# Expert rows filled with pad values ahead of the scatter, weights of the middle tiles copied by VectorE

**Trace summary.** The page is one execution under the profiler, slowest core; times in us unless marked ns, Lnnn a source line. Parts: engine busy times, 40 slices in busy tenths (PEclk is TensorE's granted clock), DMA queues, the critical chain, the costliest instruction groups (busy, mean ns, idle before and its releaser), DMA issues.

```text
span 238.1 us, 4747 instructions
## 1 busy us (share of the span) xinstructions
PE 191.9 (81%) x1532; PEld 149.8 (63%) x1532; DVE 117.5 (49%) x451; ACT 109.4 (46%) x269; POOL 93.6 (39%) x116
## 2 busy tenths in 40 slices
PE   6999974996999996998989997542977788699920
PEld 3962323995999985666768666331866677599810
DVE  1945935233233278788988597876732222011000
ACT  3434885453544666222334737518433334355410
POOL 4000037773450373730000006751546527277770
PEclk9999996799999999999999979955699979999995
DMA  7992315298384672210101002135246766522220
GB/s 180 367 390 71 91 55 220 74 302 321 132 205 151 225 172 78 55 36 1 47 0 44 3 0 78 57 123 182 64 121 155 160 149 151 67 40 34 24 12 7
DMA packets 25343, 27.65 MB, mean 116 GB/s; under 512 B 3656, under 2 KB 20168, under 8 KB 25320
## 3 DMA queue, kind: packets, MB, share of 16 engines
q1 hardware_dynamic: 16672, 20.69, 25.6%
q0 software_dynamic: 5072, 4.68, 11.9%
q10 hardware_dynamic: 3576, 2.00, 3.2%
HBM read 11.13 MB, written 7.24 MB: 77 GB/s over the span
## 4 chain that ended last, share of the span: by engine, by line
PE 42%; DVE 16%; DMA 12%; SPq 10%; issue 7%; ACT 4%; POOL 4%; POOLq 1%; DVEq 1%; ACTq 0%
PE bank L1164 11%; PE bank L1102 4%; DMA ring<-table 3%; SPq L311 3%; POOL w1f L396 3%; PE bank L1151 2%; PE bank L1152 2%; PE bank L1153 2%; PE bank L1097 2%; DMA x<-x_in 2%; PE bank L1228 2%; PE bank L1229 2%; PE bank L1230 2%; SPq L313 2%; PE bank L1122 2%
## 5 line engine op out<-in xcount | busy, mean ns | idle before, releaser
L421 POOL DMA_INDIRECT out<-ybuf,ringX x23 | 36.1, 1569 | 24.7 <-ACT ybuf L489 18.8
L1164 PE MATMUL bank<-ring,act 128*128 128x128 f32 x304 | 44.7, 291 | 0.0
L859 DVE TENSOR_TENSOR xl<-bank,xh 128x128 f16<-128x128 f32 x46 | 13.1, 290 | 63.8 <-ACT xh L461 63.5
L389 POOL DMA_INDIRECT ringX<-rows,idx x23 | 22.6, 983 | 42.1 <-DMA rows<-xn 28.9
L1164 PEld LDWEIGHTS bank<-ring,act 128*128 128x128 f32 x304 | 37.5, 194 | 2.6
L414 POOL DMA_INDIRECT rows<-pay,pos x16 | 15.6, 972 | 51.3 <-DVE pay L725 47.0
L467 ACT ACTIVATE act<-bank 128x512 f32<-128x512 f32 x46 | 27.5, 597 | 17.8 <-PE bank L1153 15.0
L1151 PE MATMUL bank<-xh,ring 128*128 128x128 f16 x152 | 31.2, 237 | 2.9 <-DMA ring<-table 1.9
L1152 PE MATMUL bank<-xl,ring 128*128 128x128 f16 x152 | 31.2, 236 | 0.0
L1153 PE MATMUL bank<-xh,ring 128*128 128x128 f16 x152 | 31.2, 236 | 0.0
L461 ACT CAST xh<-bank 128x128 f16<-128x128 f32 x46 | 12.0, 265 | 39.5 <-PE bank L1139 39.5
(11 more groups left out here) (223 smaller groups left out, 395.8 us busy)
## 6 DMA issues: line engine op xcount, KB each, us to landing
ring<-table SPq DMA_DIRECT2D x18, 512.0 KB
w1f<-w_in SPq DMA_DIRECT2D x4, 512.0 KB, 7.4
table<-w_in SPq DMA_DIRECT2D x4, 512.0 KB, 10.6
ringX<-rows SPq DMA_DIRECT2D x23, 65.0 KB, 1.9
sorted_y<-ybuf ACTq DMA_DIRECT2D x7, 192.0 KB, 3.8
x<-x_in SPq DMA_DIRECT2D x4, 256.0 KB, 5.3
rows<-xn SPq DMA_DIRECT2D x4, 256.0 KB, 2.3
out<-x SPq DMA_DIRECT2D x4, 256.0 KB, 2.3
```

Source lines behind the costliest of these rows:

```text
L389: nc.gpsimd.indirect_dma_start(out=ringX[:, n % RX, 0:D], out_offset=None, in_=rows0, in_offset=bass.IndirectOffsetOnAxis(ap=idx[:, n:n + ...
L421: nc.gpsimd.indirect_dma_start(out=out, out_offset=bass.IndirectOffsetOnAxis(ap=ringX[:, n % RX, D:D + 1].bitcast(U32), axis=0), in_=ybuf[ ...
L1164: last = nc.tensor.matmul(o, act[:, n % RING, c * P:(c + 1) * P], weights_of(n)[1][:, c * P:(c + 1) * P], start=False, stop=(c == HC - 1))
```

**Timings so far.**

| | before |
|---|---|
| median of 3 runs | 243.28 us (242.62 to 243.37) |
| profiled execution, its time | 239.93 us |
| profiled execution, its span | 238.1 us |
| mean granted TensorE clock | 0.923 |
| TensorE matmuls busy | 191.9 us (81%) |
| VectorE busy | 117.5 us (49%) |
| ScalarE busy | 109.4 us (46%) |
| GpSimd busy | 93.6 us (39%) |
| the big hardware queue (q1) | 20.69 MB, 25.6% of 16 DMA engines' span |
| VectorE's weight copies (line 868, half of each copy) | 20, mean 444 ns |
| GpSimd's gather back of the first block (line 396) | 16, from 80.4 us, the last from 102.9 us, 2.6 us to land |
| GpSimd's final adds (line 421) | 23, mean 1,569 ns |

**Computes.**

```python
x = x + 0.5 * ffn(layernorm(x), ...)      # x: 2048 tokens (8 sequences of 256) of width 128
x = x + attention(layernorm(x), ...)      # linear attention with a 5-tap convolution of v
x = x + 0.5 * ffn(layernorm(x), ...)

def ffn(x, Wr, br, W1, b1, W2, b2):       # 8 experts, 128 -> 512 -> 128, one expert per token
    router_probs = softmax(x @ Wr + br)
    top_probs = max(router_probs)
    top_idx = argmax(router_probs)
    h = gelu(einsum('bsd,edh->bseh', x, W1) + b1, approximate=False)
    expert_out = einsum('bseh,ehd->bsed', h, W2) + b2
    return expert_out[top_idx] * top_probs
```

**Modification.** The regions of `rows1` lose their extra 128 rows. During attention, after the first block's results are gathered back, SyncE fills all eight regions and the spare rows behind them with pad rows, four rows (2,080 bytes) a descriptor; GpSimd waits for that before its first scatter, and the eight pad writes between the row loads are gone. VectorE copies the weights of all middle tiles, so SyncE loads none of them. The last group's scales and choice stand ahead of VectorE's first copies, two of which move behind the first turned tiles; ScalarE takes the exponentials of that group ahead of its payload, with the table asked for earlier. TensorE gets 12 matmuls on a spare tile around the last ranks. VectorE weighs group 0 before it places it.

```diff
-REGION = TOKENS + P
+REGION = TOKENS
+PADROWS = 4
...
-        padrow, padtab = sb("padrow", [P, PAY]), sb("padtab", [P, EXPERTS], I32)
+        padrow = sb("padrow", [P, PADROWS, PAY])
...
         def copied(n):
-            return n == 0 or n % 2 == 1
+            return n == 0 or n % 2 == 1 or n >= NT + EARLY
...
 # SyncE's queue
             sp.wait_ge(pads_set, 1)
-            sp.dma_start(rows1[PADBASE:ROWS1, :].rearrange("(b p) w -> p b w", p=P), padrow[:, None, :].to_broadcast([P, EXPERTS, PAY])
-                         ).then_inc(spare_rows, 16)
-
-            def write_pads(e):
-
-                r = sp.value_load(padtab[0:1, e:e + 1], min_val=0, max_val=PADBASE)
-                sp.dma_start(rows1[bass.ds(r, P), :], padrow[:]).then_inc(padded, 16)
+            for t in range(NB // 2, NB):
+                sp.wait_ge(back_done[t], 16)
+            flat = padrow[:].rearrange("p k w -> p (k w)")
+            for c in range(4):
+                sp.dma_start(rows1[0:PADBASE, :].rearrange("(e c p k) w -> c p e (k w)", e=EXPERTS, c=4, k=PADROWS)[c],
+                             flat[:, None, :].to_broadcast([P, EXPERTS, PADROWS * PAY])).then_inc(cleared, 16)
+            sp.dma_start(rows1[PADBASE:ROWS1, :].rearrange("(b p k) w -> p b (k w)", p=P, k=PADROWS),
+                         flat[:, None, :].to_broadcast([P, 2, PADROWS * PAY])).then_inc(cleared, 16)
...
             sp.wait_ge(tables_ready, 3)
-            sp.wait_ge(padtab_ready, 1)
-            sp.wait_ge(spare_rows, 16)
             sp.wait_ge(scattered[2], 16 * 4)
-            for i in range(EARLY, FIXED):
-                load_rows(NT + i)
-                load_weights(NT + i)
-                if i - EARLY >= FIXED - EARLY - EXPERTS:
-                    write_pads(i - FIXED + EXPERTS)
-            sp.wait_ge(padded, 16 * EXPERTS)
-            for i in range(FIXED, NT):
+            for i in range(EARLY, NT):
+                if i == FIXED:
+                    sp.wait_ge(fixed_ready, 1)
                 load_rows(NT + i)
...
 # GpSimd, before the scatters of the second routing
+            pool.wait_ge(cleared, 16 * 5)
...
 # ScalarE, before the second expert phase
             raw_copy(7, 3, 5)
+            nc.scalar.activation(spare[:, 6:7], eps[:], ACT.Exp)
+            probability(3, 12, 4, ld1)
             payload(2)
-            probability(3, 12, 4, ld1)
...
 # VectorE
             def first_copies(f):
                 v.wait_ge(tables_ready, f + 1)
-                for i in range(3):
-                    copy_weights(f * NT + i)
+                copy_weights(f * NT)

             def first_tiles(f):
                 n0 = f * NT
                 for i in range(3):
                     turned_low(n0 + i)
-                    if i:
-                        copy_weights(n0 + i + 2)
+                    copy_weights(n0 + i + 1)
+                copy_weights(n0 + 4)
...
             early_tiles()
-            first_copies(1)
             scales(U_F1 + 2, 2)
             choose(3, *GROUPS1[2], 2, ld1, hot1[2])
+            first_copies(1)
             place1(2)
...
 # TensorE
+            def keep_busy(count):
+                for _ in range(count):
+                    nc.tensor.matmul(bank[4][:], warm[:, 0:P], warm[:], start=True, stop=True)
...
             logits_of_group(2)
+            keep_busy(8)
             ranks(3, GROUPS1[2][1], hot1[2])
+            keep_busy(4)
```

More of the change, by code:

```diff
@@ L119, in program @@
         warm = sb("warm", [P, HIDDEN], F16)
-        spare = sb("spare", [P, 1])
+        spare = sb("spare", [P, 8])
         iota16, negid16 = ch[:, H_IOTA:H_IOTA + P], ch[:, H_NEGID:H_NEGID + P]
@@ L221, in program @@
         pay_ready, pos1_ready = sem("pay_ready"), sem("pos1_ready")
-        spare_rows, padded, padtab_ready = sem("spare_rows"), sem("padded"), sem("padtab_ready")
+        cleared, fixed_ready = sem("cleared"), sem("fixed_ready")
         scattered = [sem(f"scattered{g}") for g in range(3)]
@@ L252, in copied, with copies_up_to @@
         def copied(n):
-            return n == 0 or n % 2 == 1
+            return n == 0 or n % 2 == 1 or n >= NT + EARLY
+        def copies_up_to(n):
+            return (min(n, NT + EARLY - 1) + 1) // 2 + 1 + max(0, n - NT - EARLY + 1)
         def fixed(n):
@@ L269, in wait_weights @@
             if copied(n):
-                eng.wait_ge(w_copied, (n + 1) // 2 + 1)
+                eng.wait_ge(w_copied, copies_up_to(n))
             else:
@@ L379, in _ @@
             pool.wait_ge(pool_step, 1)
-            nc.gpsimd.memset(padrow[:, D:D + 1].bitcast(I32), TOKENS).then_inc(pads_set, 1)
+            nc.gpsimd.memset(padrow[:, :, D:D + 1].bitcast(I32), TOKENS).then_inc(pads_set, 1)
             pool.wait_ge(head_loaded, 16)
@@ L572, in _ @@
             sc.wait_ge(warm_set, 2)
-            nc.scalar.activation(spare[:], eps[:], ACT.Sqrt)
+            nc.scalar.activation(spare[:, 0:1], eps[:], ACT.Sqrt)
             sc.wait_ge(wr_centred, 1)
@@ L607, in _ @@
             probability(0, 0, NB, ld0)
-            nc.scalar.activation(spare[:], eps[:], ACT.Gelu)
+            nc.scalar.activation(spare[:, 1:2], eps[:], ACT.Gelu)
             def first_norms(i):
@@ L614, in first_norms @@
                 if i == NT - 3:
-                    nc.scalar.activation(spare[:], eps[:], ACT.Sqrt)
+                    nc.scalar.activation(spare[:, 2:3], eps[:], ACT.Sqrt)
                 if i == NT - 2:
@@ L645, in _ @@
             spread(2)
+            nc.scalar.activation(spare[:, 3:4], eps[:], ACT.Exp)
             payload(0)
@@ L648, in _ @@
             gates(3)
-            nc.scalar.activation(spare[:], eps[:], ACT.Sqrt)
+            nc.scalar.activation(spare[:, 4:5], eps[:], ACT.Sqrt)
             deviations(U_F1 + 1)
@@ L654, in _ @@
             probability(2, 8, 4, ld1)
-            nc.scalar.activation(spare[:], eps[:], ACT.Sqrt)
+            nc.scalar.activation(spare[:, 5:6], eps[:], ACT.Sqrt)
             deviations(U_F1 + 2)
             raw_copy(7, 3, 5)
+            nc.scalar.activation(spare[:, 6:7], eps[:], ACT.Exp)
+            probability(3, 12, 4, ld1)
             payload(2)
-            probability(3, 12, 4, ld1)
-            nc.scalar.activation(spare[:], eps[:], ACT.Gelu)
+            nc.scalar.activation(spare[:, 7:8], eps[:], ACT.Gelu)
             experts(1)
@@ L819, in fixed_rows @@
                 link(nc.vector.tensor_tensor(take[:], take[:], early[:], ALU.add))
-                nc.vector.tensor_tensor(rowtab[:, FIXED:NT], take[:], base, ALU.add)
-                nc.vector.tensor_copy(padtab[:], run[:]).then_inc(padtab_ready, 1)
+                nc.vector.tensor_tensor(rowtab[:, FIXED:NT], take[:], base, ALU.add).then_inc(fixed_ready, 1)
             def early_tiles():
@@ L1058, in _ @@
                 elif a == 2:
+                    weigh(1, *GROUPS1[0], pay[:, 0:8, D + 1])
                     place1(0)
                 gate_mix(a)
-                if a == 2:
-                    weigh(1, *GROUPS1[0], pay[:, 0:8, D + 1])
                 mask_kv(a + 1)
@@ L1326, in _ @@
             pe.wait_ge(warm_set, 1)
-            for _ in range(6):
-                nc.tensor.matmul(bank[4][:], warm[:, 0:P], warm[:], start=True, stop=True)
+            keep_busy(6)
             pe.wait_ge(head_loaded, 16)
```

**After the run.** Change in run time: -4.1%.

The changed kernel takes 231.87 us (median of 4 executions, 230.02 to 235.35) against 242.95 us for the kernel before on the same chip (4 executions, 241.98 to 243.37): a ratio of 0.9594, 95% interval 0.950 to 0.969. Medians and ranges hold all executions, while ratios and their intervals leave out those that the chip ran in a slower state, so a ratio is not the quotient of its two medians. The medians differ by 11.08 us. The two profiled executions differ by 10.2 us of span, and it is this difference that can be followed line by line.

A forecast was written before the change was run, and what follows sets the result against it. The prediction took SyncE's queue, not TensorE, to bound the second expert phase: 10.6 us plus 1 us make 11.6 us, less about 0.6 us for an imperfect pace, so 243.28 - 11.0 = 232.3 us, 8 in 10 between 228.5 and 237.0 us.

The forecast's parts named there:

- The middle stage: Second expert phase, first middle to first fixed tile: ten tiles go in 20.2 us instead of 30.84 us, 10.6 us less.
- The reserve: About 0.6 us left for an imperfect pace, since GpSimd's final adds just fit a pace of 2.02 us.
- The head: Start of the second expert phase: two early VectorE copies leave the way and exponentials precede the payload, 1 us less.
- The sum: Whole kernel: 10.6 us and 1 us make 11.6 us, less about 0.6 us for imperfect pace; 11.0 us forecast.
- The fill: From near 106 us, 8.5 MB plus 0.5 MB at 339 GB/s: about 27 us, ending near 133 us, before the first scatter.
- the way to slower: Fill gets only some 120 GB/s, lasts until 181 us, holds scatters back 37 us: near 269 us; slower by over 0.3%: 0.04.

**Why the prediction was right.**

The forecast was 232.3 us by SyncE's queue giving ten middle tiles back to TensorE; it came out at 231.87 us.

**The main cause.** Before, SyncE's queue issued a row load for each middle tile, weights for every second one and eight pad writes, 23 transfers one after another at 1.26 us each in the mean. Then it waited 2.4 us for the last pad write to land before it loaded the rows of the first fixed tile. So the ten middle tiles took 30.84 us, 3.1 us a tile, where TensorE needs 2.02 us. After, the queue holds row loads only and they take 21.38 us: 9.46 us of the 10.2 us by which the span fell. That it is the issues and not the bytes was shown by cutting the weight transfers to a sixteenth of their bytes while issuing all of them: the stage took 28.51 us, 2.33 us less, while with VectorE's copies in their place, and no other change, it took 23.23 us, 7.61 us less. Of the 10.6 us over TensorE's own pace, by these figures, the bytes are 2.3 us, the landing of the last pad write is 2.4 us on the chain of waits, and the rest, an estimate of 5.9 us, is issue time. No run took the landing away and left the eight issues, so those two are parted by the chain alone.

**The middle stage, predicted 10.6 us less 0.6 us for an imperfect pace.** It gave 9.46 us. The reserve was right in kind but not in its reason: GpSimd's adds kept their pace. What cost about 1.1 us were two waits for rows, behind a slot of the row ring: with eight slots a row load must wait until the final add eight tiles back has landed (3.36 us and 3.50 us in the chain), and then lands in 3.34 us and 3.39 us itself. With ten slots TensorE waited for rows nowhere after tile 1. With eight slots and without the extra matmuls it waited only once, behind the middle stage, so the chain shows the slots as the cause and the ten-slot run only agrees.

**The head, predicted 1 us.** The turn of tile 5 came 0.82 us earlier, but the term was put down to the wrong part of the change. From the last update of x to ScalarE's first copy of a turned tile it took 12.34 us before and 10.76 us after: moving choice and exponentials ahead is worth 1.6 us there. At the turn of tile 5, however, only 0.7 us was left (22.32 us to 21.61 us), and with the old head it took 21.80 us both with the fill alone and with fill and copies. So some 0.2 us came of the reordering and 0.5 us of the table of pad addresses, which SyncE no longer waits for. The rest of the 1.6 us is lost by tile 2: TensorE waits for its rows and turns it at 166.18 us after and 166.50 us before, and VectorE makes its low half at 167.27 us and 167.29 us. Behind it stand a copy and the table of middle rows on VectorE in both kernels, and the low half of tile 3 comes at 172.64 us after and 172.99 us before. The size of 1 us was near by luck, the reason was not right.

**The sum.** The two terms gave 9.46 and 0.82 us, 10.3 us where 11.0 us were forecast. That the medians lie 11.08 us apart, nearer to the forecast than its terms, is luck within a spread of 230.02 to 235.35 us.

**The fill, predicted 27 us and over near 133 us, ahead of the first scatter at 144.1 us.** It moved at 376 to 378 GB/s and was over soon after 130 us; the way to slower needed a third of that rate.

**The two parts overlap.** The fill alone brought the middle stage to 23.10 us, the copies alone to 23.23 us, both to 21.15 us. Each alone takes about 7.7 us off, together 9.7 us: once the queue is about as fast as TensorE, the next issues taken out of it are worth little: here 1.95 us for five issues of 512 KB each, where the same five gave 7.61 us with the pad writes still in the queue.

**Issue time beside transfer time.** The Trainium skill, page DMA: Bandwidth & Descriptors, section Issuing engines are not separate DMA queues, says that starting DMAs from several engines only saves the sequencer's time to initiate them, "which is usually small relative to the DMA itself". By that rule the transfers themselves would have set the pace. This trace differs: a row load lands in a median of 1.9 us but costs its queue 1.1 us, and with two or three such issues a tile SyncE was slower than TensorE's 2.02 us.

**VectorE's copies beside the adds.** The Trainium skill, page SBUF — State Buffer, section Who interferes with whom, says that VectorE in a two-port mode and GpSimd share a pair of ports, and that whoever issues first holds it for the whole instruction and fully blocks the other. Five more copies on VectorE could have slowed the final adds by it, though no row shows the mode of the copies. The adds took 1,574 ns in the mean against 1,569 ns, and 1.60 to 1.61 us each while copies ran against 1.55 to 1.56 us later. That is 0.05 us an add, far less than the 0.43 us of half a copy, and the adds had it to spare.

**What to carry to other kernels.**

Count the issues that one queue has to make for each tile, and set their sum against the time of the slowest engine for a tile: a queue can be the bottleneck while its engine shows no busy time and the DMA engines are at 64%. Work that can be done for any outcome (here, filling a whole region instead of the few rows that turn out to be open) may move many times the bytes and still be free, if it lies where the DMA engines are idle. When two cures act on the same queue, cost them together and stop at the pace of the next engine.

**What the runs showed that was not expected.**

A store from SBUF to HBM in pieces of 2,080 bytes ran at 376 to 378 GB/s over 24 us, more than the 339 GB/s worked out from the whole program, and attention beside it showed no loss.

Behind an issue on SyncE's queue the next one came 1.1 to 1.2 us later for 32 KB and 65 KB; each is preceded by reads of an address (0.27 us and 0.15 us in the chain), so address and issue together make the price. With 512 KB of weights two issues ahead, the read of the address alone took 0.57 to 0.88 us, and the issue came 1.42 to 1.73 us after the one before it.

One row load right behind 512 KB of weights landed after 4.44 us, where the median is 1.9 us; others in that place took 2.5 to 3.0 us, and single ones with no weights in the queue up to 3.9 us.

With the extra matmuls the granted clock from 164 to 170 us was 0.72, where the kernel before had 0.50, but the turn of tile 5 came 21.61 us after the last update of x, and 21.56 us without them: the turns of the first three tiles waited 0.68, 1.04 and 0.76 us for rows.
